# Transposed mixings as one plain float32 product, and a reordered opening, in a four-layer graph kernel

### What is the reference?

```python
# x: [128, 64, 512], adj: [128, 64, 64], all float32
# layer 0: hypergraph convolution, twice, with a layer norm between them
m   = Be[:, :, None] * jnp.einsum('nce,nch->neh', H, xw)
out = Dn[:, :, None] * jnp.einsum('nce,neh->nch', H, m)      # + b
# layer 1: three graph convolutions
def _gcn_layer(x, adj, W, b):
    support = jnp.einsum('bnf,fh->bnh', x, W)
    return jnp.einsum('bnm,bmh->bnh', adj, support) + b
x = relu(_gcn_layer(h, adj, W1, b1)); x = relu(_gcn_layer(x, adj, W2, b2))
out = _gcn_layer(x, adj, W3, b3)
# layer 2: attention diffusion over adj, layer 3: mean aggregation over adj
# around each of the four layers: x = x + layer(relu(layernorm(x)))
```

### What was edited?

A mixing's operands are no longer split. Per block of 128 features it was one product of 256 columns (high and low adjacency side by side) and one of 128 columns; in the first group of layer 0 it was three products of 128 columns. Now it is one plain float32 product of 128 columns, in both. The steps that split the features in layers 0 and 1 and the adjacency in layer 1 are gone; a new step "msplit" splits the layer 0 adjacency product, which the later mixing back ("adjb") still needs. The output lies in one bank, so that its low part is one VectorE subtraction in place of two operations. In the tables, w0b blocks 10 to 12 and the first row vectors are fetched ahead of the fourth tile of x and the second group's adjacency, the first weight products of two tiles are interleaved by halves ("lin1x"), and there are 12 more passes without use (23 "spin" and "hold" passes where 11 were). All other tables are reordered too.

```diff
-        ("load_x", 0, 1), ("load_x", 0, 0), ("load_x", 0, 2), ("load_adj", 0, 0), ("fetch", 0), ("load_adj", 0, 1),
+        ("load_x", 0, 0), ("load_adj", 0, 0), ("load_x", 0, 1), ("load_x", 0, 2), ("load_adj", 0, 1), ("fetch", 0),
...
-        ("fetch", 8), ("fetch", 9), ("load_x", 0, 3), ("fetch", 10), ("fetch", 11), ("vectors", 0), ("load_adj", 1, 0),
-        ("fetch", 12), ("fetch", 13), ("fetch", 14), ("fetch", 15), ("vectors", 1), ("load_x", 1, 0), ("load_x", 1, 1),
+        ("fetch", 8), ("fetch", 9), ("fetch", 10), ("fetch", 11), ("fetch", 12), ("vectors", 0), ("load_x", 0, 3),
+        ("load_adj", 1, 0), ("fetch", 13), ("fetch", 14), ("fetch", 15), ("vectors", 1), ("load_x", 1, 0),
...
-        ("warm", 4), ("spin", 4), ("hyp", 0, 0), ("spin", 4), ("adj0", 0, 0), ("hyp", 0, 1), ("spin", 3),
-        ("adj0", 0, 1), ("lin1a", 0, 0), ("lin1a", 0, 1), ("lin1", 0, 0), ("hyp", 0, 2), ("adj0", 0, 2),
+        ("warm", 4), ("spin", 4), ("hyp", 0, 0), ("spin", 4), ("adj0", 0, 0), ("hyp", 0, 1), ("spin", 2),
+        ("adj0", 0, 1), ("spin", 5), ("lin1x", 0, 0), ("lin1x", 0, 2), ("lin1x", 0, 3), ("lin1x", 0, 1),
+        ("lin1", 0, 0), ("hyp", 0, 2), ("lin1", 0, 1), ("adj0", 0, 2), ("spin", 6), ("lin1a", 0, 2), ("hyp", 0, 3),
+        ("hold", 2), ("adj0", 0, 3), ("lin1", 0, 2), ("lin1a", 0, 3), ("tra", 0, 0), ("vecsum", 0), ("tra", 0, 1),
...
-            def mix_summed(t, done):
-                for k in range(KB):
-                    at = summed(t)[:, k // 2, (k % 2) * P:(k % 2 + 1) * P]
-                    rows = slice(k * P, (k + 1) * P)
-                    nc.tensor.matmul(at, row_hi[:, t, rows], adj_hi[:, t, :], start=k % 2 == 0, stop=False,
-                                     skip_group_check=True)
-                    nc.tensor.matmul(at, row_hi[:, t, rows], adj_lo[:, t, :], start=False, stop=False, skip_group_check=True)
-                    last = nc.tensor.matmul(at, row_lo[:, t, rows], adj_hi[:, t, :], start=False, stop=True,
-                                            skip_group_check=True)
-            def mix_transposed(t):
-                for k in range(KB):
-                    at = ps[:, t, k // 2, (k % 2) * 2 * P:(k % 2 + 1) * 2 * P]
-                    nc.tensor.matmul(at, row_hi[:, t, k * P:(k + 1) * P],
-                                     adj_both[:, t, :, :].rearrange("p h n -> p (h n)"), start=k % 2 == 0, stop=False,
-                                     skip_group_check=True)
-                    last = nc.tensor.matmul(at[:, 0:P], row_lo[:, t, k * P:(k + 1) * P], adj_hi[:, t, :],
-                                            start=False, stop=True, skip_group_check=True)
+            def mix_transposed(at, rows, adjacency, done=None):
+                for k in range(KB):
+                    last = nc.tensor.matmul(at(k), rows[:, k * P:(k + 1) * P], adjacency, start=True, stop=True)
...
-                    wait_split_row(pe, 0, g, t)
-                    pe.wait_ge(s0["m_lo"], i)
+                    pe.wait_ge(s["norm"], i)
+                    pe.wait_ge(s0["m_full"], i)
...
-                    pe.wait_ge(s1[f"row{c - 1}_lo"], i)
+                    pe.wait_ge(s1[f"row{c - 1}"], i)
...
-            def low_part(t, left, left_done, i):
-                V.tensor_tensor(blocks(left), halves(t)[0], blocks(f32(col_hi[:, t, :])), ALU.subtract).then_inc(left_done, 1)
-                dve.wait_ge(left_done, i)
-                return V.tensor_tensor(blocks(col_lo[:, t, :]), halves(t)[1], blocks(left), ALU.add)
...
-                    low_part(t, wide[:, t, F:HID], s1[name[:4] + "_left"], i).then_inc(s1[name[:4] + "_lo"], 1)
-                if name in ("lin0hi", "lin1hi"):
-
-                    c = int(name[3])
-                    dve.wait_ge(s1[f"row{c}_hi"], i)
-                    V.scalar_tensor_tensor(row_lo[:, t, :], ps[:, t, 1, :], 0.0, f32(row_hi[:, t, :]),
-                                           ALU.max, ALU.subtract).then_inc(s1[f"row{c}_lo"], 1)
+                    lo_of(col_lo[:, t, :], ps[:, t, 0, :], col_hi[:, t, :]).then_inc(s1[name[:4] + "_lo"], 1)
```

More of the change, by code:

```diff
@@ new lines @@
+        ("load_x", 1, 1), ("wv", 0), ("load_x", 1, 2), ("store", 0, 0), ("load_x", 1, 3), ("store", 0, 1),
+        ("fetch", 16), ("store", 0, 2), ("load_x", 2, 1), ("fetch", 20), ("bk", 0), ("load_x", 2, 2), ("store", 0, 3),
+        ("fetch", 18), ("fetch", 17), ("fetch", 21), ("fetch", 19), ("load_x", 2, 0), ("b1", 0), ("fetch", 22),
+        ("fetch", 23), ("fetch", 25), ("fetch", 24), ("load_x", 2, 3), ("load_adj", 2, 0), ("fetch", 27),
+        ("store", 1, 0), ("fetch", 26), ("store", 1, 1), ("b1", 1), ("load_x", 3, 0), ("store", 1, 2),
@@ new lines @@
+        ("load_x", 3, 2), ("store", 1, 3), ("load_x", 3, 1), ("load", 0), ("load_x", 3, 3), ("store", 2, 0),
+        ("load", 1), ("load_adj", 3, 0), ("store", 2, 1), ("load_x", 4, 0), ("store", 2, 2), ("load_x", 4, 2),
+        ("load_x", 4, 1), ("store", 2, 3), ("load_x", 4, 3), ("load", 2), ("store", 3, 0), ("store", 3, 1),
+        ("load_x", 5, 0), ("load", 3), ("load_res", 4, 1), ("load_x", 5, 1), ("store", 3, 2), ("load_res", 4, 0),
+        ("store", 3, 3), ("load_res", 4, 3), ("load_x", 5, 2), ("load_x", 5, 3), ("load_adj", 4, 0),
@@ new lines @@
+        ("load_adj", 5, 0), ("store", 4, 0), ("load_res", 5, 0), ("store", 4, 1), ("load_x", 6, 0), ("load_res", 4, 2),
+        ("load_x", 6, 1), ("load_res", 5, 1), ("load", 4), ("store", 4, 2), ("store", 4, 3), ("load_x", 6, 2),
+        ("load_x", 6, 3), ("load_res", 5, 3), ("load", 5), ("load_adj", 6, 0), ("store", 5, 0), ("load_res", 5, 2),
+        ("load_x", 7, 0), ("store", 5, 1), ("load_res", 6, 0), ("load_rows", 6, 0), ("load_res", 6, 1),
+        ("store", 5, 3), ("store", 5, 2), ("load_res", 6, 3), ("load_x", 7, 1), ("load_x", 7, 2), ("load_x", 7, 3),
@@ new lines @@
+        ("adj0x", 0, 0), ("adj0x", 0, 1), ("adj0x", 0, 2), ("adj0x", 0, 3), ("split", 0), ("split", 1), ("split", 2),
+        ("split", 3), ("split", 4), ("split", 5), ("split", 6), ("norm", 0, 2), ("split", 7), ("split", 8),
+        ("split", 9), ("split", 10), ("split", 11), ("hyp", 0, 2), ("adj0", 0, 2), ("msplit", 0, 2), ("lin1", 0, 0),
+        ("norm", 0, 3), ("split", 12), ("hyp", 0, 3), ("split", 13), ("split", 14), ("split", 15), ("adj0", 0, 3),
+        ("lin1", 0, 1), ("vecsplit", 0), ("midnorm", 0, 0), ("midnorm", 0, 1), ("tra", 0, 0), ("tra", 0, 1),
@@ new lines @@
+        ("lin1", 1, 0), ("lin1", 1, 1), ("midnorm", 1, 0), ("midnorm", 1, 1), ("lin1", 1, 2), ("seedb", 1, 0),
+        ("seedb", 1, 1), ("tra", 1, 0), ("seedb", 1, 2), ("tra", 1, 1), ("midnorm", 1, 2), ("vecsplit", 1),
+        ("vecsplit", 2), ("split", 17), ("seedb", 1, 3), ("tra", 1, 2), ("lin1", 1, 3), ("split", 18), ("vecsplit", 3),
+        ("trb", 1, 0), ("trb", 1, 1), ("trb", 1, 2), ("split", 19), ("split", 20), ("split", 21), ("msplit", 1, 1),
+        ("msplit", 1, 2), ("midnorm", 1, 3), ("linb", 1, 0), ("split", 22), ("linb", 1, 1), ("tra", 1, 3),
@@ L178 @@
+        ("c21", 7, 1),
     ],
@@ new lines @@
+        ("adj0hi", 1, 0), ("adj0hi", 1, 1), ("adjb", 0, 1), ("vj", 3), ("adjb", 0, 2), ("linb", 0, 3),
+        ("adj0hi", 1, 2), ("lin1", 1, 0), ("adjb", 0, 3), ("lin1", 1, 1), ("adj0hi", 1, 3), ("mid", 1, 0),
+        ("mid", 1, 1), ("lin1", 1, 2), ("mid", 1, 2), ("tra", 1, 0), ("tra", 1, 1), ("lin1", 1, 3), ("vecsplit", 1),
+        ("vecsplit", 2), ("tra", 1, 2), ("vecsum", 1), ("mid", 1, 3), ("trb", 1, 0), ("vecsplit", 3), ("vecsum", 2),
+        ("vecsum", 3), ("trb", 1, 1), ("trb", 1, 2), ("stats", 2, 0), ("tra", 1, 3), ("stats", 2, 1), ("stats", 2, 2),
@@ new lines @@
+        ("adj1", 5, 2), ("adj1", 5, 3), ("z6", 5, 1), ("z7", 5, 1), ("tr", 6, 0), ("stage", 30), ("adj0", 5, 0),
+        ("stage", 31), ("sums", 6, 0), ("adj0", 5, 1), ("sums", 6, 1), ("stage", 32), ("c11", 6, 0), ("adj0", 5, 2),
+        ("adj0", 5, 3), ("stage", 34), ("asplit", 6, 0), ("asplit", 6, 1), ("asplit", 6, 2), ("tr", 6, 1),
+        ("tr", 6, 2), ("c22", 6, 0), ("c12", 6, 0), ("c21", 6, 0), ("asplit", 6, 3), ("stats", 7, 0), ("stats", 7, 1),
+        ("stats", 7, 2), ("stats", 7, 3), ("tr", 6, 3), ("asplit", 7, 0), ("asplit", 7, 1), ("asplit", 7, 2),
@@ new lines @@
+        ("resid", 1, 3), ("split", 18), ("split", 19), ("mid", 1, 3), ("split", 20), ("split", 21), ("stats", 2, 0),
+        ("msplit", 1, 1), ("msplit", 1, 2), ("split", 22), ("stats", 2, 1), ("stats", 2, 2), ("split", 23),
+        ("split", 24), ("msplit", 1, 3), ("stats", 2, 3), ("split", 25), ("resid", 2, 0), ("resid", 2, 1),
+        ("resid", 2, 2), ("split", 26), ("split", 27), ("stage", 0), ("stage", 1), ("stage", 2), ("stage", 3),
+        ("stats", 3, 0), ("resid", 2, 3), ("stats", 3, 1), ("stage", 4), ("stats", 3, 2), ("stats", 3, 3),
@@ new lines @@
+        ("stage", 5), ("stage", 6), ("stage", 7), ("resid", 3, 0), ("stage", 8), ("stage", 9), ("stage", 10),
+        ("resid", 3, 1), ("resid", 3, 2), ("resid", 3, 3), ("stats", 4, 0), ("stats", 4, 1), ("stats", 4, 2),
```

(133 more changed lines are left out.)

214 lines of the change are left out of this document (64 added, 150 removed), and 125 rows, old and new, of the table ORDER.

### What does the profiler show before the change?

One profiled execution on the slowest core, in us unless ns is written; L12 is line 12 of the kernel. 1 busy time (PEld: TensorE's weight loads), 2 busy tenths in 40 slices (PEclk: granted clock), 3 DMA queues, 4 the chain that ended last, 5 costly groups with the idle time before them and its releaser, 6 DMA issues.

```text
span 347.3 us, 5531 instructions; the slowest of 8 cores (343.9 to 347.3 us)
## 1 busy us (share of the span) xinstructions
PE 336.4 (97%) x1748; PEld 281.4 (81%) x1748; DVE 256.2 (74%) x553; ACT 207.5 (60%) x393; POOL 241.4 (70%) x349
## 2 busy tenths in 40 slices
PE   8888999999999999999999999999999999999995
PEld 4677788888878888888878888888998888688884
DVE  4679996775667556667777858998798867968755
ACT  3567773551585587657563656676674768826452
POOL 4484395979946797559649736887955899894472
PEclk9999999999999999999999999999999999999999
DMA  6977026000225365540704142351147317542443
GB/s 144 243 190 183 0 64 181 30 28 35 91 62 166 91 173 118 141 132 0 209 5 121 32 121 76 94 184 60 46 132 206 116 34 166 166 100 98 139 121 121
DMA packets 26178, 38.39 MB, mean 111 GB/s; under 512 B 7843, under 2 KB 9123, under 8 KB 26150
## 3 DMA queue, kind: packets, MB, share of 16 engines
q1 hardware_dynamic: 26150, 38.04, 39.1%
HBM read 29.64 MB, written 8.39 MB: 110 GB/s over the span
## 4 chain that ended last, share of the span: by engine, by line
PE 59%; DMA 11%; POOL 11%; DVE 7%; ACT 4%; issue 4%; SPq 3%; DVEq 0%; POOLq 0%; ACTq 0%
PE ps L840 18%; PE ps L842 18%; PE ps L841 17%; POOL w_lo L1910 6%; DMA raw<-wk 4%; PE ps L913 3%; DMA vi_bc<-w0a 3%; DMA raw<-w0b 2%; DMA out<-x_res 2%; POOL x_res L2005 1%; DMA raw<-w_t 1%; ACT w_hi L1196 1%; PE ps L878 1%; SPq L617 1%; POOL rstd L1932 1%
## 5 line engine op out<-in xcount | busy, mean ns | idle before, releaser
L840 PE MATMUL ps<-w_hi,col_hi 128*128 128x512 f32 (+1 forms) x288 | 113.6, 394 | 2.0 <-ACT ps L1196 0.5
L842 PE MATMUL ps<-w_hi,col_lo 128*128 128x512 f32 (+1 forms) x288 | 110.8, 385 | 0.0
L841 PE MATMUL ps<-w_lo,col_hi 128*128 128x512 f32 (+1 forms) x288 | 110.6, 384 | 0.0
L1910 POOL TENSOR_TENSOR w_lo<-raw,w_hi 128x512 fp32r<-128x512 f32 x40 | 52.4, 1323 | 23.3 <-ACT w_hi L1196 23.3
L840 PEld LDWEIGHTS ps<-w_hi,col_hi 128*128 128x128 f32 x288 | 54.1, 188 | 14.7 <-issue 1.9
L842 PEld LDWEIGHTS ps<-w_hi,col_lo 128*128 128x128 f32 x288 | 54.1, 188 | 11.2
L841 PEld LDWEIGHTS ps<-w_lo,col_hi 128*128 128x128 f32 x288 | 54.2, 188 | 9.8
L1196 ACT ACTIVATE col_hi<-ps 128x512 fp32r<-128x512 f32 (+1 forms) x66 | 36.7, 569 | 29.6 <-PE ps L913 11.9
L840 PE MATMUL ps<-w_hi 128*128 128x512 f32 (+1 forms) x100 | 35.4, 354 | 0.4 <-ACT wide L1196 0.4
L841 PE MATMUL ps<-w_lo,w_hi 128*128 128x512 f32 (+1 forms) x100 | 34.7, 347 | 0.0
L842 PE MATMUL ps<-w_hi,w_lo 128*128 128x512 f32 (+1 forms) x100 | 34.7, 347 | 0.0
(11 more groups left out here) (196 smaller groups left out, 728.6 us busy)
## 6 DMA issues: line engine op xcount, KB each, us to landing
out<-x_res SPq DMA_DIRECT2D x31, 256.0 KB, 3.3
x_in<-out SPq DMA_DIRECT2D x24, 256.0 KB, 3.0
x_res<-out SPq DMA_DIRECT2D x16, 256.0 KB, 3.9
raw<-wk SPq DMA_DIRECT2D x14, 256.0 KB, 4.5
raw<-w SPq DMA_DIRECT2D x12, 256.0 KB, 3.0
x_in<-x SPq DMA_DIRECT2D x8, 256.0 KB, 3.9
raw<-w_t SPq DMA_DIRECT2D x8, 256.0 KB, 5.1
raw<-w0a SPq DMA_DIRECT2D x4, 256.0 KB, 5.6
```

Of the source, the lines that this page charges most:

```text
L840: nc.tensor.matmul(out_ap, lhs_hi, rhs_hi, start=start, stop=False, **checks)
L841: nc.tensor.matmul(out_ap, lhs_hi, rhs_lo, start=False, stop=False, **checks)
L842: return nc.tensor.matmul(out_ap, lhs_lo, rhs_hi, start=False, stop=stop, **checks)
L1910: return Q.tensor_tensor(out_ap, full, f32(hi), ALU.subtract)
```

### What were the times without the change?

| what | value |
|---|---|
| time, median of 3 runs | 350.09 us |
| profiled execution, its own time | 349.15 us |
| its span (slowest core; all cores 343.9 to 347.3) | 347.3 us |
| granted TensorE clock of the slowest core | 1.000 |
| PE (matmul) busy | 336.4 us, 97% |
| VectorE, ScalarE, GpSimd busy | 256.2, 207.5, 241.4 us |
| PE busy in 0 to 20 us, 20 to 40 us | 17.45 us, 17.78 us |
| PE busy in 300 to 347 us | 42.67 us |
| VectorE reads of a mixing's output, 28 each of two kinds | 683 and 691 ns each |
| low parts of the features on GpSimd, 18 | 1350 ns each |

### What did the forecast say?

TensorE was taken to bound the kernel nearly everywhere. From 350.1 us, 1.5 (mixing blocks), 1.0 (first group) and 0.7 us (layer 1 chains) were subtracted, giving 346.9 us, range 344.0 to 350.0 us.

### What happened to the run time?

The edit saved 1.2% of the run time.

The changed kernel takes 345.57 us (median of 6 runs, 345.19 to 346.62); the kernel before, in the same series, 349.45 us. The ratio is 0.9881, with a 95% interval of 0.9856 to 0.9906: 4.2 us less (3.3 to 5.0). Over all series the kernel before had a median of 350.2 us.

The account below looks back on a forecast made before the run.

Parts of the forecast that it names:

- A mixing's price: TensorE's own time: a mixing block falls from 0.233 to 0.22 us, over 112 blocks 1.5 us saved.
- The first group: First group's blocks, on TensorE: from 0.36 to 0.22 us, 16 blocks give 1.8 us, of which 1 us is kept.
- Extra passes: Opening: 12 more useless passes of up to 0.32 us, with the late fourth tile counted as cancelling the opening's gains.
- the better interleaving: Opening: weight products of two tiles interleaved, which should take up part of TensorE's gaps; counted as cancelled by the costs.
- Shorter chains in layer 1: Between mixing and weight product in layer 1: shorter chains may close about 0.7 us of TensorE gaps.
- mostly off the path: VectorE and GpSimd: the many vanished splits mostly do not set the end, as these engines have slack.
- The way to 352 us: Strongest slower case: opening 3.8 us longer, blocks stay at 0.23 us, 1.8 us saved; slower by over 0.2% had 0.09.

Follow-up runs that it names:

- one that took 443 us: The changed kernel with layer 1's feature splits, second VectorE operations and low parts put back, plain float32 products kept: 443.26 us.

### Why was the prediction near, and where it fell short?

The forecast was 346.9 us, 3.2 us less; the kernel took 345.57 us, 4.2 us less. The range of 344.0 to 350.0 us held it. The main cause of the measured gain is that TensorE, which is busy without a gap in most of the kernel, spends less on each mixing (the product of the features and the adjacency): with nothing but the mixings' matmuls replaced, the kernel before became 2.1 us faster (1.2 to 3.1), half of the gain. The other half needed the lighter other engines and the reordered lists of steps together, and was not taken apart further. That the total came near is in part luck: one term brought nothing, and more than that came from a place for which the sum had no term.

- **A mixing's price.** It was to fall from 0.93 to 0.88 us outside the first group, which gives 1.5 us. Start to start, where no wait is between, it fell from 0.91 to 0.86 us (means over all cores), 28 x 0.05 = 1.5 us. The difference was right, both levels were 0.02 us too high. With the waits counted it is 0.94 to 0.87 us. The source was a good one: two plain products of another kind in the same trace.
- **The first group.** 1.8 us of TensorE time were to go; 4 x (1.37 - 0.88) = 2.0 us went. But 1.0 us was counted as gain and none arrived: at 45 us the clock time plus the priced work still ahead is the same in both kernels (337.3 and 337.2 us). The first weight product starts 1.1 us later (15.6 against 14.5 us, mean of the cores), as it waits for GpSimd's part of the weights (1.3 us on every core) and not for the mixing. In the old opening, the three kernels with plain products (nothing else changed, one VectorE step fewer, no low parts) stood at 336.3, 337.1 and 336.6 us, and the changed kernel with its loads in the old order at 336.3 us, with the first weight product at 14.9 us. So a part of the 1.0 us is there and the new order of loads seems to lose it, but its times, 344.63 and 346.62 us, don't show that.
- **Extra passes.** They were set against the better interleaving, as costs of up to 12 x 0.32 us. They cost nothing: without 13 of the 23 the kernel took 345.89 us, the same, and the waits that they fill showed as gaps, behind which four of eight cores ran for a time at half clock.
- **Shorter chains in layer 1.** 0.7 us was counted. From 120 to 220 us the mean core wins 1.9 us, of which 24 x 0.05 = 1.2 us is the mixings' price, or 1.1 us by the run with the matmuls alone. The rest, 0.7 to 0.8 us, bears the term out. That the vanished operations are "mostly off the path" needs a second half: in the old tables, taking all the low parts out as well gave 347.2 us, 0.2% beyond the cheaper matmuls; in the new ones, putting a single VectorE step back behind each of layer 1's 24 mixings cost about 4.7 us (351.2 us, where the kernel before took 350.7 us in the same series). Work off the path is free only at the place where the list has room for it.
- **The step that failed** is the sum itself, "350.1 - 1.5 - 1.0 - 0.7": it followed one core, and the time is that of the slowest of eight. The median core won 2.1 to 2.8 us (345.1 in two series of the kernel before, 345.8 over all of them, to 343.0), less than the sum; the slowest one won 4.5 us (348.3 to 343.8), as the distance between the two shrank from 2.6 us (1.8 to 3.2 by series) to 0.8 us. This spread of the cores is the term that the sum put at nothing. That distance is largely clock: in the kernel before, 48 of 312 core spans have a mean granted clock under 0.990, and over its spans a clock lower by 0.015 goes with 3.9 us more; in the changed kernel none of 48 has. All the kernels with plain products together, but for one that took 443 us, have 1 of 304, and the run that replaced the matmuls and nothing else 0 of 80, so the products are what takes away the long dips. By which mechanism is not shown. The traces give a hint: in the profiled executions of these kernels half clock in the opening lasted 3.4 us all nine times, while with split products it lasted 10.2 us on two cores of six, from 11.1 and 11.8 us on and through two mixings of 12 products each. Filling two of the gaps of the old opening with passes did not take the dips away (351.3 against 350.7 us, 15 of 72 against 20 of 104). The rest of the distance, 0.8 to 1.4 us in the kernels with the new tables against 1.3 to 2.4 with the old ones and plain products, is not isolated.

The way to 352 us (extra passes and late fourth tile lengthen the opening by 3.8 us, blocks stay at 0.23 us) failed in its first part by the run without the passes, and in its second by the 0.217 us of a block (0.227 before).

### What carries over to other kernels?

Where TensorE is full, price the instruction shape first: start-to-start distances of the same kind of product elsewhere in the trace forecast the new mixing to some hundredths of a microsecond. With several cores look at all spans and clocks, not only at the slowest core's trace: here a core whose mean clock was lower by 0.015 took about 4 us longer, and such a core set the time in 24 of 38 executions of the kernel before. And operations taken off engines with slack are worth little until the order lists are laid out anew; once they are, a single one put back at each mixing can cost as much as the whole change brought.

### What did the runs show of the hardware?

A plain float32 product of 128 columns (two records) takes 0.217 us of TensorE over a row of three mixings, less than the 0.227 us of a float32r product of 256 columns and one of 128, and less than three float32r products of 128 columns (0.33 to 0.36 us). A float32r product of 128 columns among its like starts every 0.11 us, half of the 0.228 us of one of 512, for a quarter of the columns.

Behind gaps of 1.2 to 3.2 us in the opening the granted clock fell on some cores and not on others that had the same gap: with 2.48 us on cores 0, 1 and 3 of the run without the passes, cores 1 and 3 had 0.66 in 15 to 20 us and core 0 had 1.00. In the worst case (the kernel before with its gaps filled, core 3, 3.23 us) it stayed at 0.50 from 15 to 20 us, in which TensorE was busy all the time. In the run of 443 us, a stretch with TensorE busy 54% ran at 0.62.

The levels seen are two, 2.4 GHz and 1.2 GHz: 0.50 is the lowest value of a stretch, and a product of 512 columns among its like takes 0.40 or 0.62 us. The Trainium skill, "TensorE: Matmul & The Clock Gate", Part 1, says that outside a die-wide current limit the gate knows only full and half rate. The traces agree.
